# Router scores from per-chunk sums, and a new place for three pieces of work in an AdaLN block

## Chip, core and metric

The kernel runs on one core of a Trainium2 chip, as one program written engine by engine: TensorE (PE), VectorE (DVE), ScalarE (ACT), GpSimd (POOL) and SyncE (SP, which issues nearly all DMAs). Each engine runs its own list in order; semaphores are the only ties between the lists. The metric is device time in microseconds (us) of one execution.

## What is computed

A transformer block with adaptive layer norm, on x of 2 batches x 2048 tokens x 256 features:

```python
mod = (silu(c) @ wmod)                     # sa, ca, ga, sb, cb, gb; 256 columns each, per batch
h = layernorm(x) * (1 + ca) + sa
x = x + ga * linear_attention(h)           # 16 heads of 16, rope, elu+1 features, W_out
h = layernorm(x) * (1 + cb) + sb           # "h2"
scores = mean_over_tokens(h) @ Wr + br     # 8 experts
e = argmax(scores)                         # one expert for the whole batch
x = x + gb * (relu(h @ W1[e] + b1[e]) @ W2[e] + b2[e])
```

Linear attention needs, over all tokens, the sum of key features times values; here it is taken as key features times the normalised x, and W_v is applied afterwards. The gates ga and gb are kept at least 0.25 away from zero. All results are float32 in accuracy: large products are split in a high and a low part and run in three passes.

## The kernel before, in words

Each batch `b` is cut into `NC` = 4 chunks `c` of 512 tokens. For a chunk, `norm_stats` (DVE) takes mean and variance, `norm` (POOL, L391) makes from them the inverse deviation `rstd` and the offset `nmr` in four tiny instructions (L396 to L404 for the first norm, L406 to L412 for the second), `normalise_first` (ACT, L561) writes the normalised rows `xhat`, `turn` (PE, L1107) transposes them into PSUM, and `modulate` (ACT, L572) scales and shifts them into `hfull` (and `hhi` for a split chunk). `h_low` (POOL, L414) makes the low part. Then come, for keys, `k_product` (PE), `k_products` (DVE, L806, the two rope products), `k_rope` (POOL, L437, their difference and sum, L440 and L441), `k_exp` (ACT, L613, L616 and L617) and `k_feature` (DVE, L823, L828, the tile `kf`); for queries `q_product`, `q_products` (L798, L799), `q_rope` (L424, L425), `q_exp` (L610, L611) and `q_feature` (L804). Last, `kth` (PE, L1207, line L1213) adds the chunk's key features times `xhat` into `psG`: these are the key sums. The key sums of chunk c - 1 stand behind the q product of chunk c.

While batch 1 goes through its chunks, batch 0's second norm (h2) is finished beside it: `normalise` (ACT, L552, line L557) and `modulate(1, ...)` (L584), whose second output adds up each chunk's h2 over tokens into `hsum`, one column for each of the two halves of the features and each chunk. When all four columns stand, the router chooses the expert: `route_mean` (DVE, L832: L835 sums the columns into `hsr`, L837 divides by 2048 into `hmean`), `route_scores` (PE, L1148, line L1154: two matmuls of `hmean` with `Wr`), `route_index` (DVE, L839: bias, maximum, index `topi`). SP reads the index and loads that expert's weights; ACT and POOL split them (L643, L446) for `hidden(0)`, the first product of the expert part (PE, L1089 into `psT`), which stands right behind the last key sums of batch 1. From there on the expert part of both batches fills the rest, 64 steps of `hidden` and `project`; the router of batch 1 runs inside it, at step 12.

The order of work on every engine is written out by hand: the loops over `b` and `c` at L477 to L497 (POOL), L665 to L686 (ACT), L968 to L1006 (DVE) and L1331 to L1358 (PE), with conditions such as `(b, c) == (0, 1)` that put a piece at one place. There is no scheduler. A few lines that set the waits:

```python
def normalise_first(b, c):                       # ACT, waits for POOL's offset of this chunk
    act_e.wait_ge(s_nmr, 2 * ON_ACT.index((b, c)) + 2)
...
def q_product(b, c):                             # PE, psQ is free once DVE has read the chunk before
    if c >= 1:
        pe.wait_ge(s_qm, b * NC + c)
...
def h2_high():                                   # ACT, L602, ahead of the last keys of batch 1
    act_e.wait_ge(s_q, B * NC)
```

Of the kernel before, what the change touches and what calls it, by code (L numbers as in the profile page):

```python
# [31 lines left out]
P = 128  # L32
# [33 lines left out]
def build(nc, x, wqk, wv, wout, wr, br, w1, b1t, w2, b2, c_t, wmod, eye, ropeq, ropek, mask_kv, mask_h, out):  # L66
    with ExitStack() as ctx:
# [20 lines left out]
        hsr = sb("hsr", [P, KD])  # L88
        hmean = sb("hmean", [P, KD])
# [113 lines left out]
        s_hm = sem("hmean_ready")  # L203
# [178 lines left out]
        def _(pool):  # L382
# [94 lines left out]
            for b in range(B):  # L477

                for c in range(NC):
                    if b >= 1 and c == 0:  # L480
                        k_rope(b, c)
                        h_low(b, c + 1)
                        norm(1, b - 1, 2)
                    else:
                        if b >= 1 and c == 1:
                            norm(1, b - 1, 3)
                        if c + 1 < NC:
                            h_low(b, c + 1)
                        if (b, c) == (0, 1):
                            norm(0, b, 3)  # L490
                        k_rope(b, c)
                    if (b, c) == (B - 1, NC - 1):
                        for f in range(LEAD - 1):
                            w1_low(0, f)
                    if (b, c) != (B - 1, NC - 1):
                        q_rope(b, c)
                    if b + 1 < B and c == 2:  # L497
                        norm(0, b + 1, 0)
# [47 lines left out]
        def _(act_e):  # L546
# [25 lines left out]
            def modulate(n, b, c):  # L572
# [9 lines left out]
                else:  # L582
                    for k in range(KD):
                        last = act_e.activation(h2T[:, b, k, toks(c)], turn_ps(n, b, c)[:, k, :], ACT.Identity,  # L584
                                                bias=modcol[:, b, SB, k:k + 1], scale=modcol[:, b, CB, k:k + 1],
                                                accum_out=hsum[:, k, c:c + 1])
# [78 lines left out]
            for b in range(B):  # L665

                for c in range(NC):
# [6 lines left out]
                    if b >= 1 and c == 2:  # L674
                        normalise(b - 1, 3)
                    if c >= 1:
                        q_exp(b, c - 1)
                    if b >= 1 and c == 1:
                        modulate(1, b - 1, 2)
                    if (b, c) == (0, 1):  # L680
                        normalise_first(b, 3)
# [4 lines left out]
                    k_exp(b, c)  # L686
                if b == B - 1:
# [67 lines left out]
        def _(dve):  # L755
# [76 lines left out]
            def route_mean(b):  # L832

                dve.wait_ge(s_hT[1], b * NC + NC)
                dve.tensor_reduce(hsr[:], hsum[:], AX.X, ALU.add).then_inc(s_hsr, 1)  # L835
                dve.wait_ge(s_hsr, 3 * b + 1)
                dve.tensor_scalar(hmean[:], hsr[:], 1.0 / T, None, ALU.mult).then_inc(s_hm, 1)  # L837

            def route_index(b):  # L839
# [3 lines left out]
                dve.tensor_tensor(score[:], route_ps(b)[0:1, 0, 0:E], br_sb[:], ALU.add).then_inc(s_hsr, 1)  # L843
                dve.wait_ge(s_hsr, 3 * b + 2)
                dve.max(top8[:], score[:]).then_inc(s_hsr, 1)
                dve.wait_ge(s_hsr, 3 * b + 3)
# [121 lines left out]
            for b in range(B):  # L968

                for c in range(NC):  # L970
                    if c == NC - 1 and b >= 1:
                        route_index(b - 1)
# [20 lines left out]
                    if c == 2 and b >= 1:  # L993
                        route_mean(b - 1)
# [58 lines left out]
            for t in range(B * NG):  # L1053
# [12 lines left out]
                if t == TURN2[NC - 1] + 1:  # L1066
                    route_mean(B - 1)
# [15 lines left out]
        def _(pe):  # L1083
# [64 lines left out]
            def route_scores(b):  # L1148
                pe.wait_ge(s_hm, b + 1)
# [3 lines left out]
                for k in range(KD):  # L1153
                    mm = pe.matmul(route_ps(b)[0:1, 0, 0:E], hmean[:, k:k + 1], wr_sb[:, k, :],  # L1154
                                   start=(k == 0), stop=(k == KD - 1))
# [175 lines left out]
            for b in range(B):  # L1331

                for c in range(NC):
# [4 lines left out]
                    if (b, c) not in EARLY:  # L1338
                        k_product(b, c)
                        if c + 1 < NC:  # L1340
# [5 lines left out]
                    q_product(b, c)  # L1346
                    if b >= 1 and c == 0:
# [124 lines left out]
```

## Time and profile before

| | us |
|---|---|
| median of 3 runs | 347.72 |
| the three runs | 347.64, 347.72, 348.44 |
| the profiled execution, its own time | 348.37 |
| its span, first to last instruction | 346.6 |
| PE busy in the span | 335.9 (97%) |
| DVE busy | 252.4 (73%) |
| POOL busy | 172.1 (50%) |
| ACT busy | 157.4 (45%) |

The profile is that of one execution; times in its views count from the first instruction of the span, and 1.8 us of the execution's own time lie outside it. A busy share says little by itself: PE is close to full over the whole span, so what can change the time are the few places at which PE stands still or runs at a lower clock, and what the other engines do just before them.

### The profile page before, as it was taken

To read this page: it belongs to the slowest core of one execution; us is meant where nothing else is said; L and a number is where in the kernel's file an instruction comes from. 1 tells how busy PE (TensorE), PEld (TensorE's weight loads), DVE (VectorE), ACT (ScalarE), POOL (GpSimd) and SP (SyncE) were. 2 spreads that over 40 slices of the span, in tenths; PEclk is the share of its full clock that TensorE was granted. 3 is DMA by queue.
4 is the path that set the end of the run, shared out by engine and by line. 5 is a ranking of instruction groups with operands and counts; after the bars stand their busy time and mean duration, and the time that the engine had idled before them with its cause. 6 is when DMAs were issued, how large, how long until landed. Compare 5 with 4: busy or idle time off the path is not lost.

```text
span 346.6 us, 5211 instructions
## 1 busy us (share of the span) xinstructions
PE 335.9 (97%) x1938; PEld 282.1 (81%) x1938; DVE 252.4 (73%) x422; ACT 157.4 (45%) x274; POOL 172.1 (50%) x181
## 2 busy tenths in 40 slices
PE   8999899999999979999999999999999999999996
PEld 4767677789788958788999898888888888888895
DVE  4599897698686776778896744738998587494752
ACT  1565845465898855235496422233443222222220
POOL 2449686289885973478994103007993220020200
PEclk9999999999999989999999999999999999999999
DMA  7992000000000024000000063100101001010011
GB/s 264 381 358 72 0 2 0 1 3 2 1 0 2 0 90 169 0 3 0 2 0 3 0 203 117 62 0 0 61 2 61 3 0 61 2 61 0 2 61 61
DMA packets 14890, 18.27 MB, mean 53 GB/s; under 512 B 1554, under 2 KB 12946, under 8 KB 14866
## 3 DMA queue, kind: packets, MB, share of 16 engines
q1 hardware_dynamic: 14066, 16.90, 14.6%
q10 hardware_dynamic: 800, 1.05, 0.9%
q8 instruction: 15, 0.25, 0.3%
q14 instruction: 9, 0.07, 0.1%
HBM read 13.76 MB, written 4.19 MB: 52 GB/s over the span
## 4 chain that ended last, share of the span: by engine, by line
PE 74%; POOL 8%; ACT 6%; DVE 5%; DMA 3%; issue 2%; SPq 1%; ACTq 0%; DVEq 0%; POOLq 0%
PE psT L1089 26%; PE psK L1089 7%; PE psG L1213 6%; PE psQ L1089 5%; PE psG L1305 4%; PE psK L1305 3%; PE psQ L1305 3%; DMA xres<-x 3%; PE psG L1307 2%; POOL qs L434 2%; PE psG L1265 2%; PE psQ L1265 2%; PE psK L1307 2%; PE psQ L1307 2%; PE psK L1243 2%
## 5 line engine op out<-in xcount | busy, mean ns | idle before, releaser
L659 ACT ACTIVATE act<-psT,b1c 128x512 f32<-128x512 f32 x64 | 43.8, 687 | 99.5 <-PE psT L1089 85.5
L467 POOL TENSOR_TENSOR xres<-xres,gb_b 128x1024 f32<-128x1024 f32 x8 | 20.3, 2534 | 100.4 <-PE psK L1307 39.5
L920 DVE CAST a_late<-act 128x512 fp32r<-128x512 f32 x32 | 25.4, 793 | 23.7 <-ACT act L659 23.7
L1089 PE MATMUL psT<-h2hi_even,w1split 128*128 128x512 f32 x128 | 35.9, 401 | 0.0
L1089 PE MATMUL psT<-h2hi_odd,w1split 128*128 128x512 f32 x128 | 35.2, 396 | 0.0
L1213 PE MATMUL psG<-xhat,kf 128*128 128x259 f32 x128 | 29.2, 382 | 1.3 <-DVE kf L828 0.9
L920 DVE CAST a<-act 128x512 fp32r<-128x512 f32 x32 | 17.6, 550 | 17.5 <-ACT act L659 17.3
L1213 PEld LDWEIGHTS psG<-xhat,kf 128*128 128x128 f32 x128 | 24.0, 189 | 6.7 <-issue 1.7
L922 DVE TENSOR_TENSOR a_late<-act,a_late 128x512 fp32r<-128x512 f32 x32 | 25.9, 810 | 1.1
L922 DVE TENSOR_TENSOR a<-act,a 128x512 fp32r<-128x512 f32 x32 | 24.8, 775 | 1.1
L1089 PEld LDWEIGHTS psT<-h2hi_even,w1split 128*128 128x128 f32 x128 | 22.0, 188 | 4.3 <-issue 0.4
L776 DVE BATCH_NORM_STATS2 stats<-xres 128x6 f32<-128x256 f32 x64 | 22.4, 411 | 3.8 <-DMA xres<-x 3.8
L1089 PEld LDWEIGHTS psT<-h2hi_odd,w1split 128*128 128x128 f32 x128 | 21.8, 188 | 3.8
L424 POOL TENSOR_TENSOR tq<-tq,uq 128x512 f32<-128x512 f32 x8 | 12.5, 1567 | 18.1 <-DVE uq L799 18.1
L446 POOL TENSOR_TENSOR w1split<-rawcat,w1split 128x256 fp32r<-128x256 f32 x16 | 16.4, 1035 | 7.2 <-ACT w1split L643 7.2
L1089 PE MATMUL psT<-h2lo_even,w1split 128*128 128x512 f32 x64 | 19.9, 391 | 0.0
L1089 PE MATMUL psT<-h2lo_odd,w1split 128*128 128x512 f32 x64 | 19.8, 391 | 0.0
L568 ACT ACTIVATE xhat<-xres,nmr,rstd 128x256 f32<-128x256 f32 x28 | 14.5, 592 | 6.2 <-POOL nmr L404 6.2
L828 DVE SCALAR_TENSOR_TENSOR kf<-uk,tk 128x1024 f32<-128x1024 f32 (+1 forms) x10 | 11.7, 1170 | 7.7 <-ACT tk L617 7.7
L434 POOL TENSOR_TENSOR qs<-qf,tk 128x1024 f32<-128x1024 f32 x5 | 12.2, 2432 | 9.5 <-ACT tk L626 9.5
L804 DVE SCALAR_TENSOR_TENSOR qf<-uq,tq 128x1024 f32<-128x1024 f32 x8 | 12.7, 1588 | 5.1 <-ACT tq L611 5.1
L456 POOL TENSOR_TENSOR w2split<-rawcat,w2split 128x256 fp32r<-128x256 f32 x16 | 15.3, 965 | 0.0
(194 smaller groups left out, 852.0 us busy)
## 6 DMA issues: line engine op xcount, KB each, us to landing
rawcat<-w SPq DMA_DIRECT2D x4, 1024.0 KB, 7.3
xres<-x SPq DMA_DIRECT2D x7, 512.0 KB, 9.2
out<-xres SPq DMA_DIRECT2D x7, 512.0 KB, 2.9
rq<-ropeq SPq DMA_DIRECT2D x4, 512.0 KB, 9.9
rawcat<-wmod SPq DMA_DIRECT2D x1, 768.0 KB, 8.1
xres<-x ACTq DMA_DIRECT2D x1, 512.0 KB, 3.8
rawcat<-wmod SPq DMA_DIRECT2D x1, 512.0 KB, 5.4
h2T<-wqk ACTq DMA_DIRECT2D x1, 512.0 KB, 6.5
```

Source lines behind the costliest of these rows:

```text
L434: pool.tensor_tensor(qs[c % 2][:], qf[:, :, toks(c)], rwide[c % 2].unsqueeze(1).to_broadcast([P, 2, CH]), ALU.mult).then_inc(s_qs, 1)
L446: pool.tensor_tensor(w1split[:, f, 1, :, :], w1raw[:, :, at], w1split[:, f, 0, :, :].bitcast(F32), ALU.subtract).then_inc(s_w1, 1)
L456: pool.tensor_tensor(w2lo[:, f, :], w2raw[:, f, :], w2hi[:, f, :].bitcast(F32), ALU.subtract).then_inc(s_w2, 1)
L467: pool.tensor_tensor(v, v, gb_b2[:].unsqueeze(1).to_broadcast([P, TPC, D]), ALU.add).then_inc(s_xb, 1)
L659: act_e.activation(act[t % 2][:], psT[:, t % 2, :], ACT.Relu, bias=b1c[:, b, f:f + 1]).then_inc(s_act, 1)
L776: last = dve.bn_stats(stats[:, i, r, :], xres[:, b, TPC * c + r, :])
L920: dve.tensor_copy(ahi[t % RING], act[t % 2][:]).then_inc(s_ahi, 1)
L922: dve.tensor_tensor(alo[t % RING], act[t % 2][:], ahi[t % RING].bitcast(F32), ALU.subtract).then_inc(s_a, 1)
L1089: mm = pe.matmul(ps, lhs[k][a], rhs[k][r], start=first and j == 0, stop=last and j == len(passes) - 1, skip_group_check=shared)
L1213: mm = pe.matmul(psG[:, f, 0:D + 3], kf[c % 2][:, r, f * P:(f + 1) * P], xhat[c][:, r, :], start=(c == 0 and r == 0), stop=(c == NC - 1 an ...
L1305: pe.matmul(ps, ahi[t % RING][:, at], w2split[:, f, :, :].rearrange("p a n -> p (a n)"), start=(f == 0), stop=False, skip_group_check=True)
L1307: mm = pe.matmul(ps[:, 0:D], alo[t % RING][:, at], w2hi[:, f, :], start=False, stop=(f == NF - 1), skip_group_check=True)
```

## The change

Three things are done. The router's two DVE instructions that summed the columns and divided go away: PE multiplies each of the eight columns of `hsum` with its half of `Wr` and adds them up in PSUM (8 matmuls for 2), and the division by 2048 moves into the instruction that adds the bias. `route_index` moves from chunk 3 of the DVE list to chunk 2. In batch 0, the first norm of chunk 3 moves behind the key work of chunk 1: `norm(0, 0, 3)` behind `k_rope(0, 1)` on POOL, `normalise_first(0, 3)` behind `k_exp(0, 1)` on ACT with `q_exp(0, 1)` right after it, and `turn(0, 0, 3)` behind `q_product(0, 2)` on PE, so still ahead of the key sums of chunk 1. In batch 1, the h2 normalisation of chunk 3 of batch 0 moves on ACT from behind `modulate(0, 1, 3)` to behind `q_exp(1, 0)`, a chunk sooner. The new wait in `modulate` keeps `hsum` from being overwritten by batch 1 before batch 0's scores are taken.

```diff
                         if c + 1 < NC:
                             h_low(b, c + 1)
+                        k_rope(b, c)
                         if (b, c) == (0, 1):
                             norm(0, b, 3)
-                        k_rope(b, c)
...
                 else:
+                    if b >= 1 and c == 0:
+                        act_e.wait_ge(s_rt, b)
...
-                    if b >= 1 and c == 2:
-                        normalise(b - 1, 3)
-                    if c >= 1:
+                    if c >= 1 and (b, c) != (0, 2):
                         q_exp(b, c - 1)
                     if b >= 1 and c == 1:
+                        normalise(b - 1, 3)
                         modulate(1, b - 1, 2)
-                    if (b, c) == (0, 1):
-                        normalise_first(b, 3)
...
                     k_exp(b, c)
+                    if (b, c) == (0, 1):
+                        normalise_first(b, 3)
+                        q_exp(b, c)
...
-            def route_mean(b):
-
-                dve.wait_ge(s_hT[1], b * NC + NC)
-                dve.tensor_reduce(hsr[:], hsum[:], AX.X, ALU.add).then_inc(s_hsr, 1)
-                dve.wait_ge(s_hsr, 3 * b + 1)
-                dve.tensor_scalar(hmean[:], hsr[:], 1.0 / T, None, ALU.mult).then_inc(s_hm, 1)
-
...
-                dve.tensor_tensor(score[:], route_ps(b)[0:1, 0, 0:E], br_sb[:], ALU.add).then_inc(s_hsr, 1)
...
+                dve.scalar_tensor_tensor(score[:], route_ps(b)[0:1, 0, 0:E], 1.0 / T, br_sb[:], ALU.mult,
+                                         ALU.add).then_inc(s_hsr, 1)
...
-                    if c == NC - 1 and b >= 1:
-                        route_index(b - 1)
...
                     if c == 2 and b >= 1:
-                        route_mean(b - 1)
+                        route_index(b - 1)
...
-                if t == TURN2[NC - 1] + 1:
-                    route_mean(B - 1)
...
-                pe.wait_ge(s_hm, b + 1)
+                pe.wait_ge(s_hT[1], b * NC + NC)
...
                 for k in range(KD):
-                    mm = pe.matmul(route_ps(b)[0:1, 0, 0:E], hmean[:, k:k + 1], wr_sb[:, k, :],
-                                   start=(k == 0), stop=(k == KD - 1))
+                    for c in range(NC):
+                        mm = pe.matmul(route_ps(b)[0:1, 0, 0:E], hsum[:, k, c:c + 1], wr_sb[:, k, :],
+                                       start=(k == 0 and c == 0), stop=(k == KD - 1 and c == NC - 1))
...
                         k_product(b, c)
-                        if c + 1 < NC:
+                        if c + 1 < NC and (b, c) != (0, 2):
                             turn(0, b, c + 1)
...
                     q_product(b, c)
+                    if (b, c) == (0, 2):
+                        turn(0, b, c + 1)
```

On three engines the order at the places in question reads as follows. POOL in batch 0, from the low part of chunk 2 (`hlo`) to the rope sum of the queries of chunk 1 (`tq`); before:

```order
L419 TENSOR_TENSOR hlo<-hfull,hhi 128x1024
L396 TENSOR_TENSOR vare<-mv,consts 128x4
L398 TENSOR_TENSOR rstd<-vare,consts 128x4
L402 TENSOR_TENSOR mrs<-mv,rstd 128x4
L404 TENSOR_TENSOR nmr<-consts,mrs 128x4
L440 TENSOR_TENSOR tk<-tk,uk 128x4x128
L441 TENSOR_TENSOR tk<-tk,uk 128x4x128
L424 TENSOR_TENSOR tq<-tq,uq 128x512
```

and now:

```order
L416 TENSOR_TENSOR hlo<-hfull,hhi 128x1024
L437 TENSOR_TENSOR tk<-tk,uk 128x4x128
L438 TENSOR_TENSOR tk<-tk,uk 128x4x128
L393 TENSOR_TENSOR vare<-mv,consts 128x4
L395 TENSOR_TENSOR rstd<-vare,consts 128x4
L399 TENSOR_TENSOR mrs<-mv,rstd 128x4
L401 TENSOR_TENSOR nmr<-consts,mrs 128x4
L421 TENSOR_TENSOR tq<-tq,uq 128x512
```

The two rope instructions of the keys of chunk 1 (`tk`) have passed the four of chunk 3's norm.

ACT in batch 1, from the h2 normalisation of chunk 2 (the rows that write `h2T` from `xres`, whose space is used for it) to the exponentials of the queries of chunk 1; before:

```order
L557 ACTIVATE h2T<-xres,nmr,rstd 128x256 x4
L610 ACTIVATE uq<-tq 128x1024
L611 ACTIVATE tq<-tq 128x1024
L584 ACTIVATE h2T,hsum<-psT,modcol 128x512 x2
L616 ACTIVATE uk<-tk 128x1024
L617 ACTIVATE tk<-tk 128x1024
L580 ACTIVATE hfull<-psT,modcol 128x512 x2
L580 ACTIVATE hhi<-psT,modcol 128x512 x2
L557 ACTIVATE h2T<-xres,nmr,rstd 128x256 x4
L610 ACTIVATE uq<-tq 128x1024
L611 ACTIVATE tq<-tq 128x1024
```

and now:

```order
L554 ACTIVATE h2T<-xres,nmr,rstd 128x256 x4
L609 ACTIVATE uq<-tq 128x1024
L610 ACTIVATE tq<-tq 128x1024
L554 ACTIVATE h2T<-xres,nmr,rstd 128x256 x4
L583 ACTIVATE h2T,hsum<-psT,modcol 128x512 x2
L615 ACTIVATE uk<-tk 128x1024
L616 ACTIVATE tk<-tk 128x1024
L577 ACTIVATE hfull<-psT,modcol 128x512 x2
L577 ACTIVATE hhi<-psT,modcol 128x512 x2
L609 ACTIVATE uq<-tq 128x1024
L610 ACTIVATE tq<-tq 128x1024
```

The second group of four has moved up past five groups: it now stands ahead of chunk 1's keys, and no longer ahead of chunk 1's queries.

DVE in batch 1, from the query feature of chunk 1 to the key products of chunk 3; before:

```order
L804 SCALAR_TENSOR_TENSOR qf<-uq,tq 128x2x512
L798 TENSOR_TENSOR tq<-psQ,rq 128x1024
L799 TENSOR_TENSOR uq<-psQ,rq 128x1024
L835 TENSOR_REDUCE hsr<-hsum 128x2
L837 TENSOR_SCALAR hmean<-hsr 128x2
L828 SCALAR_TENSOR_TENSOR kf<-uk,tk 128x1024
L843 TENSOR_TENSOR score<-psT,br_sb 1x8
L845 MAX top<-score 1x8
L849 MAX_INDEX topi<-top,score 1x8
L820 TENSOR_TENSOR tk<-psK,rk 128x512
```

and now:

```order
L803 SCALAR_TENSOR_TENSOR qf<-uq,tq 128x2x512
L797 TENSOR_TENSOR tq<-psQ,rq 128x1024
L798 TENSOR_TENSOR uq<-psQ,rq 128x1024
L835 SCALAR_TENSOR_TENSOR score<-psT,br_sb 1x8
L838 MAX top<-score 1x8
L842 MAX_INDEX topi<-top,score 1x8
L827 SCALAR_TENSOR_TENSOR kf<-uk,tk 128x1024
L819 TENSOR_TENSOR tk<-psK,rk 128x512
```

The two mean instructions are gone, and the choice of the expert stands ahead of chunk 2's key feature.

## Rows read from the trace of the kernel before

**Rows 1.** PE's waits: line, releaser, us in total, times, longest.
```profile
PE psT L1154 <- DVE hmean L837: 2.1, 1, 2.1
```

**Rows 2.** The chain that ended last, batch 1: start us, us, what.
```profile
114.12 1.96 ACT h2T L557 x4
...
121.23 1.13 DVE uq L799
...
122.47 1.28 DVE hmean L837
...
123.79 0.25 PE psT L1154 x4
124.04 4.46 PE psQ L1089 x12
128.49 7.00 PE psG L1213 x32
```

**Rows 3.** Windows of PE: busy (instructions), granted clock, DMA.
```profile
40.00:41.50 1.50, 0.55 (x3) 1.00 0.00 0
...
125.50:126.50 1.00, 1.00 (x4) 0.50 0.00 0
```

**Rows 4.** Timeline of POOL, ACT, DVE in batch 1: start us, us, what [idle before].
```profile
107.58 0.78 ACT L584 ACTIVATE h2T<-psT,modcol 128x512 f32<-128x512 f32 x1 [1.12 <-PE psT L1121]
...
117.53 1.27 POOL L440 TENSOR_TENSOR tk<-tk,uk 128x512 f32<-128x512 f32 x1
...
118.00 1.87 DVE L804 SCALAR_TENSOR_TENSOR qf<-uq,tq 128x1024 f32<-128x1024 f32 x1 [1.64 <-ACT tq L611]
...
122.44 1.27 POOL L424 TENSOR_TENSOR tq<-tq,uq 128x512 f32<-128x512 f32 x1 [1.41 <-DVE uq L799]
123.67 2.33 POOL L425 TENSOR_TENSOR tq<-tq,uq 128x512 f32<-128x512 f32 x1
126.65 0.74 POOL L440 TENSOR_TENSOR tk<-tk,uk 128x256 f32<-128x256 f32 x1 [0.65 <-DVE uk L821]
...
128.59 1.06 ACT L606 ACTIVATE h2hi_even<-h2T 128x1024 fp32r<-128x1024 f32 x1 [0.55 <-PE psQ L1089]
...
123.65 1.21 DVE L828 SCALAR_TENSOR_TENSOR kf<-uk,tk 128x1024 f32<-128x1024 f32 x1
...
130.79 0.69 DVE L828 SCALAR_TENSOR_TENSOR kf<-uk,tk 128x512 f32<-128x512 f32 x1 [3.02 <-ACT tk L617]
```

**Rows 5.** One line, L1154: duration ns min/median/max, first and last start, form.
```profile
L1154 PE MATMUL psT<-wr_sb,hmean x4: 171/172/173, 123.8 to 123.9; 128*1 128x8 f32 x4
```

**Rows 6.** The chain that ended last, batch 0: start us, us, what.
```profile
31.56 1.15 POOL vare L396
...
32.78 1.03 POOL rstd L398
...
34.36 1.25 POOL tk L440
35.61 1.69 POOL tk L441
...
39.37 1.97 DVE kf L828
```

**Rows 7.** Timeline of DVE, ACT and PE in batch 0.
```profile
31.30 1.34 DVE L804 SCALAR_TENSOR_TENSOR qf<-uq,tq 128x1024 f32<-128x1024 f32 x1 [0.47 <-ACT tq L611]
...
35.16 2.69 DVE L862 SCALAR_TENSOR_TENSOR gate<-qf 64x512 f32<-64x512 f32 x2
...
34.40 2.08 ACT L568 ACTIVATE xhat<-xres,nmr,rstd 128x256 f32<-128x256 f32 x4 [3.13 <-POOL nmr L404]
37.33 1.06 ACT L616 ACTIVATE uk<-tk 128x1024 f32<-128x1024 f32 x1 [0.85 <-POOL tk L441]
...
36.53 1.09 PE L1121 MATMUL psT<-ident,xhat 128*128 128x128 f32 x8 [0.67 <-ACT xhat L568]
...
41.38 0.92 PE L1213 MATMUL psG<-xhat,kf 128*128 128x259 f32 x3 [0.95 <-DVE kf L828]
```

More of the change, by code:

```diff
@@ L87, in build @@
         hsum = sb("hsum", [P, KD, NC])
-        hsr = sb("hsr", [P, KD])
-        hmean = sb("hmean", [P, KD])
         score = sb("score", [1, E])
@@ L202, in build @@
         s_hsr = sem("route_chain")
-        s_hm = sem("hmean_ready")
         s_rt = sem("route_scores_in_psum")
@@ L842, in route_index @@
                 dve.wait_ge(s_const[CWR], 32)
-                dve.tensor_tensor(score[:], route_ps(b)[0:1, 0, 0:E], br_sb[:], ALU.add).then_inc(s_hsr, 1)
-                dve.wait_ge(s_hsr, 3 * b + 2)
+                dve.scalar_tensor_tensor(score[:], route_ps(b)[0:1, 0, 0:E], 1.0 / T, br_sb[:], ALU.mult,
+                                         ALU.add).then_inc(s_hsr, 1)
+                dve.wait_ge(s_hsr, 2 * b + 1)
                 dve.max(top8[:], score[:]).then_inc(s_hsr, 1)
-                dve.wait_ge(s_hsr, 3 * b + 3)
+                dve.wait_ge(s_hsr, 2 * b + 2)
                 if b >= 1:
```

## The prediction, made before the change was run

> **What bounds the kernel.** The page comes first: PE is busy 97% of the span, so only PE's few gaps and its clock can move the end. The list of PE's waits then shows one gap over 1 us in the middle of the work: the router's two matmuls waited 2.1 us for `hmean` [rows 1]. The chain of waits shows what it does to the end [rows 2]: `hmean` is its link at 122.47, then come the router's matmuls, the q product of chunk 3, the key sums of chunks 2 and 3, and from 135.49 on, right behind them, the expert part, which is PE in nearly every row. What PE gains or loses ahead of 135.49 therefore reaches the end in full. The windows by clock give the second half of the gap's price: at 125.5 to 126.5, behind it, PE was granted 0.50, that is 1.2 of its 2.4 GHz; behind the gap of 0.95 us at 40.4 to 41.4 the clock was still 1.00 [rows 3, 7].
>
> A third thing is read from the timelines: DVE and POOL get in each other's way. `hmean`, two columns wide, took 1.28 us, from 122.47 until POOL's query rotation of 122.44 had ended [rows 2, 4]. In batch 0 POOL's `vare`, four columns, asked for at the end of the low part, took 1.15 us and ended just behind DVE's L804 (31.30 + 1.34 = 32.64); the second key rotation took 1.69 us against 1.25 of the first, and two gate products 2.69 [rows 6, 7]. The two engines take turns, one instruction each, whenever DVE reads two operands from SBUF.
>
> **Batch 1, the route and the earlier normalisation.** Removed are a sum and `hmean`. But the gap does not end where the router's products could start: the q product behind them needs chunk 2's query products read by DVE, and these ended at 121.23 + 1.13 = 122.36. If they stay there, of the 2.1 us some 1.4 go.
>
> They should come sooner. The normalisation of 1.96 us stood right ahead of chunk 1's query exponentials [rows 2]; it now stands ahead of `modulate`, where ACT was idle for 1.12 [rows 4], so the keys of chunk 1 come 1.96 - 1.12 = 0.84 later. Their key feature then falls behind a query rotation of 1.27 that already runs, by an estimated 0.4 more. DVE had 1.64 idle ahead of chunk 1's query feature [rows 4], so it arrives there 1.64 - 1.25, about 0.4, sooner, at 117.6. POOL's key rotation began at 117.53 before and made the query feature wait until 118.80; now both ask within 0.1 of each other. The rotation also waits for the key products that end just ahead of the query feature on DVE's own list, so I put DVE first, which saves 0.75 of the feature's 1.87. Query products: 122.36 - 1.15 = 121.2.
>
> PE comes free at 123.79 - 2.14 = 121.65. Four of the router's matmul records took 0.25 with 0.17 for one, so each further one costs 0.026 [rows 2, 5]; sixteen hold PE for about 0.45. The q product starts at 122.1 and, at full clock, takes 2.9 (in batch 0: from 37.5, behind the transposes, to 41.38 - 0.95 = 40.43 [rows 7]), against 4.46 here. It ends at 125.0 instead of 128.49.
>
> Not all of these 3.5 us stay, since the key sums wait next. Those of chunk 2 need its key feature, which ended at 123.65 + 1.21 = 124.86. The query rotation now starts at 121.25 and holds POOL until 123.75; the feature follows it and ends at 124.9, as before. So key sums of chunk 2: 125.0 to 128.5 (half of 7.00). Those of chunk 3 need the first half of its key feature, begun at 130.79 [rows 4]. DVE's key products follow the feature directly, without the 0.5 of score and index between (estimate: the rotation at 126.65 starts 1.79 behind 124.86, and two products of a half take 1.3 of it). POOL's two rotations of 0.74 then end at 127.6 instead of 128.1. ACT's `h2_high`, which stood 0.55 waiting for the slow q product, is out of the way by 126.8, its own chain having moved with the rotation. The exponentials take 130.79 - (128.59 + 1.06) = 1.1, to 128.75; POOL's second half holds the pair until 129.0; feature 0.6: 129.6. Key sums: 129.6 + 3.5 = 133.1, against 135.49: **-2.3 us**. Bounds: with the key rotation first, the query products end at 122.5 and the same walk gives 134.4, -1.1; more than -2.4 needs an earlier key feature of chunk 2, which nothing here gives.
>
> What is moved past what: the choice of the expert passes chunk 2's key feature on DVE. DVE waits there for the router's matmuls until 122.1; behind it stand only that feature, which is held by POOL until 123.75, and what follows it. The bias instruction in its new form is in no row; even at the 1.28 of `hmean` it ends ahead of 123.75, so 0. The index is ready some 2.5 us sooner, SP has nothing else in its list there, and the two weight loads move with it, by at least what `hidden(0)` moves.
>
> **Batch 1's own router**, at step 12 of a full PE: 12 more records at 0.026, **+0.3 us** (at most 12 x 0.25 / 4 = 0.75). Its mean on DVE was off the path: 0.
>
> **Batch 0.** The key rotations of chunk 1 follow the low part: L804 holds the pair until 32.64, 1.25 each, to 35.0 instead of 37.3. Exponentials 39.37 - 37.33 = 2.0: the key feature may start at 37.1 instead of 39.37, and that is the part's purpose. But PE's transposes of chunk 3 still stand ahead of these key sums, and their norm is now the later one. From 35.0 it needs 1.8 or 1.9 alone (`rstd` to the next rotation 34.36 - 32.78 = 1.58, and `vare`). It meets the two gate products, asked for from 35.16 on, and so its last instruction comes no sooner than 37.1, when the key feature asks too. If the feature goes first, it holds the pair for 1.2 [rows 4] and the offset is ready at 38.3, or at 38.6 where the second gate product holds the feature off until 37.4. Normalised rows 2.08 later, at 40.4 to 40.7; transposes 0.9; key sums at 41.3 to 41.6, against 41.38: **+0.1 us** (-0.1 to +0.2). If the offset goes first it is ready at 37.3 and the key sums start at 40.4: -1.0. ACT's query exponentials and `modulate` behind it end before the key sums do, so they add nothing. No DMA is moved.
>
> The Trainium skill, SBUF — State Buffer, section "Who interferes with whom", has it that a DVE instruction with two SBUF inputs and a GpSimd instruction that reads SBUF exclude each other, the first to issue keeping the shared pair to its end. By that rule `rstd` keeps it for its whole 1.03, the second gate product comes behind it, and the offset is ready at the later end, 38.6. If `rstd` let go after reading, it would be 38.3. The turns in rows 6 and 7 agree with the rule for long instructions; for `rstd` no row tells which.
>
> **Sum.** -2.3 + 0.3 + 0.1 = -1.9 on the profiled execution's own 348.37: **346.5 us**. That execution lies 0.65 over the median of 347.72, as does one of the three runs; if in the other two the clock fell less, they had up to 1.5 less to regain at the q product. Against the median the forecast is -1.2 us, or 0.35%. A change under 0.3%, 1.04 us, can hardly be told from none here.
>
> **Rivals.** (a) *The clock falls in batch 0 instead.* The q product of chunk 2 now follows its key product at 35.86 (36.53 - 0.67) and ends at 38.75; PE then waits for the transposes until 40.4 to 40.7. The two gaps of 0.67 and 0.95 become one of 1.7 to 1.9, which is nearer to the 2.1 behind which the clock was halved than to the 0.95 behind which it was not. Price: what the slow stretch took from a q product, 4.46 - 2.9 = 1.5, so 348.0, slower than the median. It decides if a gap of some 1.8 is enough. For it speaks the length; against it that the runs before differ by 0.7, as if even 2.1 did not always cost the full price, and that the transposes follow at once. (b) *The key rotation takes the pair first* at 117.6: -1.1 for -2.3, so 347.7, no change. Against it: the rotation waits for the key products too. (c) *The offset beats the key feature* at 37.1: a further -1.1, 345.4, and the gap of (a) shrinks to 0.9. Against it: the gate products stand before it. (d) *The clock falls at the key sums of chunk 3*, behind the new gap of 1.1 (128.5 to 129.6): +1.5, 348.0. That gap lies near the 0.95 that cost nothing. With (a) it would be 349.5.
>
> **Chances.** Forecast 0.42, (a) 0.36, (b) 0.08, (c) 0.08, (d) alone or with (a) 0.06. The forecast has a spread of some 0.5 us around 346.5, so about two thirds of it lie beyond 0.3%; with (c) that makes faster 0.36. (a) and (b) mostly read as no change: same 0.54. (d) with (a), and the upper part of (a), give slower 0.10. The range goes from (c) to a little over (a): 345.4 to 348.3.
>
> **What would show it.** Right: PE's wait for DVE at the router gone, the q product of chunk 3 taking 2.9, a wait of about 1.1 for `kf` ahead of chunk 3's key sums, and these ending 11.5 us behind chunk 3's key product (135.49 - 121.65 = 13.8 before); in batch 0 a single PE gap of 1.7 to 1.9 for `xhat`, with key sums at 41.3 to 41.6. Wrong: a granted clock of 0.50 behind that gap (a), a query feature of 1.9 behind a key rotation (b), key sums of chunk 1 at 40.4 (c), a slow stretch from 129.6 on (d), or a PE wait for the expert's weights.

## The result and the profile after

The changed kernel takes 346.70 us (median of 5 runs, 346.40 to 346.77), beside 348.24 for the kernel before in the same runs (347.64 to 348.50). The ratio is 0.9961, with a 95% interval of 0.9947 to 0.9974: faster by 0.39%. The profiled execution took 346.7, with a span of 344.8; that of before had 348.37 and 346.6. The two profiles thus differ by 1.8 us in the span, and the medians by 1.5. Times below are in each kernel's own span.

The list of PE's waits, after (columns as in [rows 1]):

```profile
PE psT L1110 <- ACT xhat L565: 1.2, 2, 0.8
PE psG L1203 <- DVE kf L827: 1.1, 1, 1.1
PE psT L1124 <- ACT hfull L577: 0.5, 1, 0.5
```

The 2.1 us for `hmean` [rows 1] are gone and no wait for the router has come in their place. New are 0.5 for `hfull`, the modulated rows that `modulate` writes, and 1.1 for the key feature in batch 1. Before, PE waited 0.95 for a key feature too, but in batch 0, ahead of the key sums of chunk 1 [rows 7]; that wait is gone.

The timeline in batch 1, after: PE, then DVE, then POOL. What answers to it of before is in [rows 2, 4].

```profile
120.94 0.40 PE L1078 MATMUL psK<-wqk_lo,hhi 128*128 128x256 f32 x2
121.27 0.55 PE L1144 MATMUL psT<-wr_sb,hsum 128*1 128x8 f32 x16
121.75 0.74 PE L1078 MATMUL psQ<-hhi,wqk_hi 128*128 128x512 f32 x2
...
124.19 0.63 PE L1078 MATMUL psQ<-hlo,wqk_hi 128*128 128x512 f32 x2
124.74 3.77 PE L1203 MATMUL psG<-xhat,kf 128*128 128x259 f32 x16
129.63 3.77 PE L1203 MATMUL psG<-xhat,kf 128*128 128x259 f32 x16 [1.12 <-DVE kf L827]
...
117.30 1.21 DVE L803 SCALAR_TENSOR_TENSOR qf<-uq,tq 128x1024 f32<-128x1024 f32 x1
...
121.85 0.15 DVE L835 SCALAR_TENSOR_TENSOR score<-psT,br_sb 1x8 f32<-1x8 f32 x1 [0.86 <-PE psT L1144]
...
123.06 1.62 DVE L827 SCALAR_TENSOR_TENSOR kf<-uk,tk 128x1024 f32<-128x1024 f32 x1 [0.60 <-ACT tk L616]
...
128.88 0.69 DVE L827 SCALAR_TENSOR_TENSOR kf<-uk,tk 128x512 f32<-128x512 f32 x1 [1.58 <-ACT tk L616]
...
117.45 2.21 POOL L437 TENSOR_TENSOR tk<-tk,uk 128x512 f32<-128x512 f32 x1
```

The router's sixteen records (the eight matmuls of the edit) follow the last key products, which end at 120.94 + 0.40 = 121.34, without a gap. The query feature went first at 117.30 (it took the pair, in the prediction's words), so it lasted 1.21 where it had lasted 1.87 [rows 4], and POOL's key rotation, asked for at 117.45, waited behind it (2.21 for 1.27). The q product of chunk 3 takes 2.9 us again, from 121.75 to about 124.7; before it took 4.46 [rows 2]. Windows of PE (busy, granted clock, DMA) show the clock behind the router and behind the new gap at 128.5:

```profile
121.80:124.60 2.80, 2.80 (x13) 1.00 0.16 25
...
129.70:133.30 3.60, 3.60 (x17) 1.00 0.44 142
```

It is at its full 2.4 GHz in both, where [rows 3] had 1.2. The key sums of chunk 3 end at 129.63 + 3.77 = 133.40, against 135.49; behind them come 344.8 - 133.4 = 211.4 us, against 346.6 - 135.5 = 211.1.

The chain that ended last in batch 0, after:

```profile
35.44 1.47 POOL rstd L395
...
37.25 0.20 POOL nmr L401
...
37.45 2.20 POOL tq L421
39.66 1.69 POOL tq L422
...
42.33 1.04 ACT tq L610
43.37 1.35 ACT hfull L577 x2
...
44.76 1.03 PE psT L1124 x4
```

and its timeline, DVE, ACT and PE:

```profile
35.32 1.39 DVE L855 SCALAR_TENSOR_TENSOR gate<-qf 64x512 f32<-64x512 f32 x2
37.27 1.25 DVE L827 SCALAR_TENSOR_TENSOR kf<-uk,tk 128x1024 f32<-128x1024 f32 x1 [0.56 <-ACT tk L616]
...
37.49 2.08 ACT L565 ACTIVATE xhat<-xres,nmr,rstd 128x256 f32<-128x256 f32 x4 [0.25 <-POOL nmr L401]
...
39.62 1.09 PE L1110 MATMUL psT<-ident,xhat 128*128 128x128 f32 x8 [0.79 <-ACT xhat L565]
40.55 3.67 PE L1203 MATMUL psG<-xhat,kf 128*128 128x259 f32 x16
44.76 1.03 PE L1124 MATMUL psT<-wv_sb,modcol 128*2 128x256 f32 x4 [0.54 <-ACT hfull L577]
```

The two profiles also differ ahead of everything that was moved. The query feature of chunk 0 of batch 0 starts at 31.30 before [rows 7] and at 31.45 after:

```profile
31.45 1.34 DVE L803 SCALAR_TENSOR_TENSOR qf<-uq,tq 128x1024 f32<-128x1024 f32 x1 [0.47 <-ACT tq L610]
```

In the profiles of the twelve experiments it starts between 31.23 and 31.51, and the difference goes with none of the edits. Where two profiles are compared, times are therefore also counted from this start, called the mark.

The key sums of chunk 1 start at 40.55 instead of 41.38 [rows 7], 0.83 sooner, or 0.98 from the mark. Of that, 0.54 go into a new wait right behind them, and the last key products of batch 1 start 0.31 sooner, or 0.46 from the mark: at 120.94, where before there was

```profile
121.25 0.39 PE L1089 MATMUL psK<-wqk_lo,hhi 128*128 128x256 f32 x2
```

The whole span: 0.46 from batch 0, less 0.15 for the later start; 1.78 in batch 1, from the start of these last key products to the end of the key sums (135.49 - 121.25 = 14.24 before, 133.40 - 120.94 = 12.46 after); and 0.3 lost at the end: 1.8 in all.

### The profile page after: what moved, and what is told of

Same layout as the page of the kernel before. It is cut to its first block, busy times and chain, and to the rows that moved or that the text cites. A ratio compares the mean times of both kernels' runs of the same rounds, so it can differ in the third digit from the quotient of the medians.

```text
span 344.8 us, 5255 instructions
## 1 busy us (share of the span) xinstructions
PE 334.9 (97%) x1962; PEld 280.7 (81%) x1962; DVE 251.7 (73%) x418; ACT 157.5 (46%) x274; POOL 172.2 (50%) x181
## 4 chain that ended last, share of the span: by engine, by line
PE 68%; POOL 11%; ACT 8%; DVE 5%; issue 3%; DMA 3%; SPq 1%; DVEq 0%; ACTq 0%; POOLq 0%
PE psT L1078 26%; PE psK L1078 7%; PE psG L1295 4%; PE psQ L1078 3%; PE psK L1295 3%; PE psQ L1295 3%; PE psG L1203 3%; DMA xres<-x 3%; PE psG L1297 2%; POOL qs L431 2%; PE psG L1255 2%; PE psQ L1255 2%; PE psK L1297 2%; PE psQ L1297 2%; PE psK L1233 2%
## 5 line engine op out<-in xcount | busy, mean ns | idle before, releaser
L827 DVE SCALAR_TENSOR_TENSOR kf<-uk,tk 128x1024 f32<-128x1024 f32 (+1 forms) x10 | 12.5, 1246 | 6.4 <-ACT tk L616 6.4
L437 POOL TENSOR_TENSOR tk<-tk,uk 128x512 f32<-128x512 f32 (+1 forms) x10 | 13.6, 1362 | 4.3 <-DVE uk L820 4.2
```

## The experiments

The theory: the time comes from batch 1, where the gap went and the clock stayed up; batch 0 gives little. The main question is which edit does it, since the router's edit and the moved normalisation both shorten the same gap.

**The router's edit alone.** The kernel before, with the sum and the mean out, eight matmuls for two, and the expert chosen sooner:

```diff
-                dve.tensor_scalar(hmean[:], hsr[:], 1.0 / T, None, ALU.mult).then_inc(s_hm, 1)
...
-                pe.wait_ge(s_hm, b + 1)
+                pe.wait_ge(s_hT[1], b * NC + NC)
...
+                    for c in range(NC):
+                        mm = pe.matmul(route_ps(b)[0:1, 0, 0:E], hsum[:, k, c:c + 1], wr_sb[:, k, :],
```

> The kernel before with the router part alone (sums straight to PE, choice of the expert in chunk 2). Theory: the two DVE instructions were the gap, and the clock's fall behind it only followed from it. The router's matmuls then run at 121.7 (times of the profile before), the q product of chunk 3 waits until 122.4 for the query products, takes 2.9 at full clock, and key sums of chunk 3 start at about 130.2 instead of 132.0; with 0.3 lost at step 12 this is -1.4 us, ratio 0.996. Rival 1, the moved normalisation is what counts: the query products stay where they were, the key feature of chunk 3 too (130.8), so -0.9 + 0.3, ratio 0.998. Rival 2, the parts add up and this is all of the change in batch 1: -1.8.

Measured: 347.84 (347.76 to 347.98), ratio 0.9991 [0.9982, 1.0000]. Its timeline of PE:

```profile
122.63 0.73 PE L1081 MATMUL psQ<-hhi,wqk_hi 128*128 128x512 f32 x2 [0.30 <-DVE uq L801]
...
131.05 3.77 PE L1206 MATMUL psG<-xhat,kf 128*128 128x259 f32 x16 [1.84 <-DVE kf L830]
```

The theory's -1.4 did not come; the -0.6 of rival 1 did. The gap shrank to 0.30 and the clock stayed at 1.00, but what PE won beyond the clock came back as a wait of 1.84 for chunk 3's key feature. That feature hangs on DVE, POOL and ACT, not on PE, and the route alone does not bring it sooner. Beyond the clock, a gain of PE alone does not reach the end here.

**The moved normalisation alone.**

```diff
-                    if b >= 1 and c == 2:
-                        normalise(b - 1, 3)
...
                     if b >= 1 and c == 1:
+                        normalise(b - 1, 3)
                         modulate(1, b - 1, 2)
```

> The kernel before with the h2 normalisation of chunk 3 sooner, alone. Theory: the query products end at about 121.2 instead of 122.4, the mean is asked for 1.1 sooner but waits again for a query rotation of POOL, so the router's matmuls run at about 122.6 behind a gap of 1.0, and no stretch at half clock follows; -1.5 to -2.0 us with nothing lost at step 12, ratio 0.995. Then the parts of batch 1 do not add up, each takes the same gap. Rival: the gap before the router keeps its 2.1, the clock falls as before, -0.5, ratio 0.9985.

Measured: 346.96 (346.88 to 347.27), ratio 0.9966 [0.9952, 0.9979]. Its timeline of PE:

```profile
122.80 0.24 PE L1153 MATMUL psT<-wr_sb,hmean 128*1 128x8 f32 x4 [1.08 <-DVE hmean L836]
...
130.28 3.77 PE L1212 MATMUL psG<-xhat,kf 128*128 128x259 f32 x16 [0.73 <-DVE kf L827]
```

Four moved instructions of ACT give most of the change's gain: 1.48 of 1.54 us by the medians, 1.6 of 1.95 by the profiles' spans from the mark. The gap for `hmean` is halved, the clock stays up, and chunk 3's key sums start 0.8 sooner than with the route alone (0.6 from the mark).

**Batch 0's part alone** (`k_rope` ahead of `norm`, the turn of chunk 3 behind `q_product`, ACT's list to match):

```diff
+                        k_rope(b, c)
                         if (b, c) == (0, 1):
                             norm(0, b, 3)
-                        k_rope(b, c)
...
+                    if (b, c) == (0, 2):
+                        turn(0, b, c + 1)
```

> The kernel before with the batch 0 part alone. Theory from the changed kernel's trace: the offset of chunk 3 is ready at about 37.4, the key sums of chunk 1 start 0.8 to 1.0 sooner, and 0.5 of it goes to a new wait of PE for hfull of chunk 3: -0.3 to -0.5 us, ratio 0.9988. The gap at the router and the clock's fall stay. Rival, the prediction's own term: key sums at 41.3 to 41.6, +0.1, ratio 1.000.

Measured: 347.71 (347.16 to 348.12), ratio 0.9983 [0.9974, 0.9992]. The waits for `hmean` (2.15) and `hfull` (0.5) are both there. Its 11 executions fall into two groups by their mean granted clock: five at 0.994 or 0.995 took 347.92 to 348.12, six at 0.998 or more took 347.16 to 347.71. The kernel before does the same over the 72 executions timed beside these experiments: 43 at 0.994 or 0.995, 348.17 to 348.72, and 29 at 0.998 or more, 347.39 to 348.49, whose medians are 348.49 and 347.93. The two groups of before overlap, so the clock is not all of their spread. Behind the same 2.1 us gap the clock falls in some executions and not in others. Against the 27 of before that were timed beside this run, batch 0's part gains 0.5 in either group: 347.5 for 348.0, and 348.0 for 348.5, by their medians.

**Products put into the gap.** If the fall is the price, filling the gap takes it away, without any other edit. The kernel before with four products of no use ahead of the router's wait:

```diff
+                    pe.wait_ge(s_hT[1], b * NC + NC)
+                    for _ in range(4):
+                        pe.matmul(psT[:, 1, :], wv_sb[:, 0, 0:P], h2T[:, b, 0, 0:CH], start=True, stop=True)
                 pe.wait_ge(s_hm, b + 1)
```

> The kernel before with four products of 512 columns into an unused half of psT just ahead of the router's wait; their result is never read. They fill some 2 us of PE's gap and change no wait. Theory: the clock then stays at 1.00, the q product of chunk 3 takes 2.9 instead of 4.5, and the key sums of chunk 3, bound by their key feature at about 130.9, end 1.0 sooner: -1.0 us, ratio 0.997. Rival: the clock falls in spite of the work, or the key feature moves with nothing: 0, ratio 1.000. A second rival: all of 1.5 comes back, ratio 0.9957.

Measured: 348.15 (348.05 to 348.40), ratio 0.9996 [0.9987, 1.0005]. The four took 3.5 us, more than the gap, and held the router until 125.22. The q product then ran at full clock, but ended where the slow one had ended. The clock followed the theory; the size could not be read. So, with `range(2)`:

> The kernel before with two filling products instead of four, which end ahead of the mean (four lasted 3.4 us and held up the router by 1.5). Theory: the gap shrinks to some 0.4, the clock stays at 1.00 in every execution, and all times lie at the low end of the kernel before, 347.3 to 347.5, within 0.3 of each other; ratio about 0.997. Rival: the spread of the kernel before has another cause; it stays at 1 us with the gap filled.

Measured: 347.50 (347.40 to 347.70), ratio 0.9981 [0.9972, 0.9990]. Its timeline of PE:

```profile
123.80 0.24 PE L1157 MATMUL psT<-wr_sb,hmean 128*1 128x8 f32 x4 [0.42 <-DVE hmean L837]
...
130.90 3.77 PE L1216 MATMUL psG<-xhat,kf 128*128 128x259 f32 x16 [0.35 <-DVE kf L828]
```

The router starts at the very place where it started before (123.79), so nothing but the clock has changed, and the kernel is 0.9 us faster; all 11 executions lie within 0.3 and none has a mean clock under 0.998. The fall is shown as a cause, at 0.9 us of the median.

**The division taken out of the gap.** The kernel before with two products of the sum, and 1/T in the bias instruction:

```diff
-                dve.tensor_reduce(hsr[:], hsum[:], AX.X, ALU.add).then_inc(s_hsr, 1)
-                dve.wait_ge(s_hsr, 3 * b + 1)
-                dve.tensor_scalar(hmean[:], hsr[:], 1.0 / T, None, ALU.mult).then_inc(s_hm, 1)
+                dve.tensor_reduce(hsr[:], hsum[:], AX.X, ALU.add).then_inc(s_hm, 1)
```

> The kernel before with hmean alone taken out: the sum stays on DVE, PE multiplies it as it is, and the division by 2048 goes into the bias instruction, as in the change. Theory: hmean stood in the path because it waited for POOL's query rotation; without it the router's matmuls run at 122.6 instead of 123.8, the gap is 0.9, the clock stays, and the key sums of chunk 3 start when their key feature is ready, as in the router part alone (131); no 0.3 at step 12: 347.4 to 347.6, spread under 0.4, ratio 0.9975. Rival: the wait at the router has another cause than hmean; gap, spread and time as before.

Measured: 347.48 (347.39 to 347.71), ratio 0.9978 [0.9969, 0.9987]. Its timeline of PE and DVE:

```profile
122.71 0.25 PE L1153 MATMUL psT<-wr_sb,hsr 128*1 128x8 f32 x4 [0.85 <-DVE hsr L835]
...
131.06 3.77 PE L1212 MATMUL psG<-xhat,kf 128*128 128x259 f32 x16 [1.60 <-DVE kf L828]
...
122.50 0.15 DVE L835 TENSOR_REDUCE hsr<-hsum 128x2 f32<-128x8 f32 x1
```

The gap of 2.1 was 1.3 of `hmean`, standing behind POOL's rotation, and 0.8 of the query products. Without the first the time is that of the kernel with two fillers to 0.02 us, though PE's work ahead of the key sums ends 1.1 sooner: again only the clock counts, and the rest goes to the wait for the key feature.

**Everything but batch 0's part** (the first two edits together):

> The changed kernel with the batch 0 part taken back, so router part and moved normalisation together. Theory: -1.2 us against the kernel before, what the moved normalisation alone gave (the router part adds 0.3 at step 12 and takes 0.3 to 0.5 off the key feature of chunk 3), ratio 0.9965; the change is then this plus -0.3 to -0.5 from batch 0. Rival: the parts add up, -0.6 and -1.5: -2.1, ratio 0.994.

Measured: 346.84 (346.82 to 346.96), ratio 0.9960 [0.9947, 0.9973], with chunk 3's key sums from 129.86 to 133.63. Batch 0's part brings these 0.23 sooner (133.40) and the medians, which are from different sets of runs, 0.14 lower. But this profile started early, with the mark at 31.23 for 31.45; counted from it, batch 0's part is worth 0.45, which agrees with the 0.5 of its run alone. About half of the 0.98 at the key sums of chunk 1 is lost on the way.

**A later offset in batch 0.** The prediction's rival (a) asked whether a long gap there halves the clock. One more power ahead of chunk 3's `rstd`, its result overwritten, makes the gap longer:

```diff
+                    if (b, c) == (0, 3):
+                        for _ in range(1):
+                            pool.tensor_tensor(mrs[:, NC + c, :], vare[:, i, :], consts[:, 1, :], ALU.pow)
```

> The changed kernel with one more power instruction of POOL ahead of chunk 3's inverse deviation in batch 0, into a place that is overwritten later; it makes the offset about 1 us later, so that the key feature of chunk 1 takes the pair first. It plays rival (a): PE's single gap in batch 0 grows from 0.8 to about 2.1 us. Theory: key sums of chunk 1 at about 41.9 instead of 40.6, +0.8 to +1.0 us against the changed kernel, and where the clock falls behind the gap, 1.0 to 1.5 more in those executions, so their times spread by about 1 us as those of the kernel before do, while the changed kernel's spread by 0.4. Rival: the clock never falls in batch 0; times stay within 0.4 and ratio to the kernel before is about 0.998.

Measured: 348.40 (347.55 to 349.53), ratio 1.0003 [0.9988, 1.0018], in two clusters: six executions of 347.55 to 347.74 with a mean clock of 1.00, and six of 349.06 to 349.53 with 0.993 to 0.995. The profiled one is of the second. Its timeline of PE:

```profile
41.17 1.31 PE L1113 MATMUL psT<-ident,xhat 128*128 128x128 f32 x8 [2.50 <-ACT xhat L568]
42.27 5.18 PE L1206 MATMUL psG<-xhat,kf 128*128 128x259 f32 x16
```

A window of PE behind the gap (busy, granted clock, DMA):

```profile
41.80:43.80 2.00, 2.00 (x9) 0.53 0.00 0
```

The key sums take 5.18 for 3.67. The rival's mechanism is real, and its price of 1.5 is close to the 1.66 between the clusters' medians (349.30 and 347.64). Here it came behind a gap of 2.5, and by the mean clock in half of the executions; what a gap between 0.79 and 2.5 does at this place was not tried.

The same trace shows, in POOL and DVE, what the power does to DVE:

```profile
36.72 1.00 POOL L398 TENSOR_TENSOR rstd<-vare,consts 128x4 f32<-128x4 f32 x1
37.80 0.60 POOL L402 TENSOR_TENSOR mrs<-mv,rstd 128x4 f32<-128x4 f32 x1
...
37.12 1.23 DVE L830 SCALAR_TENSOR_TENSOR kf<-uk,tk 128x1024 f32<-128x1024 f32 x1 [0.56 <-ACT tk L619]
```

The key feature began inside the power `rstd` and was not held up by it (1.23). The short `mrs`, begun while the feature ran, took 0.60 instead of 0.20 and ended just behind it.

**Mending the new wait of batch 0.** The changed kernel with the query exponentials of chunk 1 back behind `modulate`:

```diff
-                    if c >= 1 and (b, c) != (0, 2):
+                    if c >= 1:
                         q_exp(b, c - 1)
...
-                        q_exp(b, c)
```

> The changed kernel with the query exponentials of chunk 1 back behind modulate of chunk 3 in batch 0 (ACT), all else as changed. Theory: modulate then runs as soon as the transposes are done, at 40.6 to 42.0, PE's wait of 0.54 for hfull goes, the queries have slack: -0.5 us against the changed kernel, ratio to before 0.994 to 0.995. Rival: the wait is replaced by one for the query or key feature of chunk 2; no change against the changed kernel.

Measured: 347.00 (346.92 to 347.09), ratio 0.9964 [0.9951, 0.9977]: 0.3 slower than the changed kernel by the medians. The wait for `hfull` is gone, but later, on PE:

```profile
59.97 2.02 PE L1202 MATMUL psG<-xhat,kf 128*128 128x259 f32 x8 [0.47 <-DVE kf L826]
```

The last key sums of batch 0 end at 61.98 for 61.66 (54.66 + 7.01 in the changed kernel's chain), 0.5 later from the mark (31.25 for 31.45). The later exponentials make a later query feature, which begins at 43.98 and takes 1.95 behind a key rotation of POOL, for 43.40 and 1.50, and the query products, POOL's rotations and the last half of the key feature follow later. A second mend on top of it, moving the norm of batch 1's chunk 0 behind `k_rope` of chunk 3 on POOL:

```diff
+                    if b + 1 < B and c == NC - 1:
+                        norm(0, b + 1, 0)
...
-                    if b + 1 < B and c == 2:
-                        norm(0, b + 1, 0)
```

> The mended kernel (query exponentials of chunk 1 behind modulate in batch 0) with POOL's norm of batch 1's first chunk behind the key rotations of chunk 3 instead of ahead of them. Theory: the mend lost because the second half of chunk 3's key feature came at 59.9 and PE waited 0.47 for it, behind POOL; with the norm out of the way the second half's rotation starts before a query feature takes the pair, the feature is ready 0.5 sooner, and the key sums end at about 61.3 instead of 62.0: 346.2 to 346.4, ratio 0.994. Rival: normalise_first of batch 1 then waits for its offset and PE for its transposes; 346.8 to 347.

Measured: 347.76 (347.63 to 347.92), ratio 0.9984 [0.9975, 0.9993]. The theory fell. The half of the key feature comes no sooner, and the moved norm is late itself. Its timeline of POOL, PE and ACT:

```profile
55.16 1.93 POOL L437 TENSOR_TENSOR tk<-tk,uk 128x256 f32<-128x256 f32 x1
...
60.18 2.02 PE L1202 MATMUL psG<-xhat,kf 128*128 128x259 f32 x8 [0.47 <-DVE kf L826]
62.63 1.09 PE L1109 MATMUL psT<-ident,xhat 128*128 128x128 f32 x8 [0.44 <-ACT xhat L565]
...
60.50 2.08 ACT L565 ACTIVATE xhat<-xres,nmr,rstd 128x256 f32<-128x256 f32 x4 [1.10 <-POOL nmr L401]
```

The rotation of 1.93 is held by DVE's query feature and not by the norm, so moving the norm could not help.

**The sum back on DVE, without the division.** The changed kernel with one `tensor_reduce` and two products for each router:

```diff
+                dve.tensor_reduce(hsr[:], hsum[:], AX.X, ALU.add).then_inc(s_hm, 1)
...
-                    for c in range(NC):
-                        mm = pe.matmul(route_ps(b)[0:1, 0, 0:E], hsum[:, k, c:c + 1], wr_sb[:, k, :],
-                                       start=(k == 0 and c == 0), stop=(k == KD - 1 and c == NC - 1))
+                    mm = pe.matmul(route_ps(b)[0:1, 0, 0:E], hsr[:, k:k + 1], wr_sb[:, k, :],
+                                   start=(k == 0), stop=(k == KD - 1))
```

> The changed kernel with the sum over chunks back on DVE (without the division), two matmuls instead of eight for the router. Theory: the 12 records less save 0.3 us at step 12, and nothing in batch 1's first router, where the key feature of chunk 3 decides: 346.4, ratio 0.994 against 0.9961 for the change measured beside another set of runs. Rival: the sum delays the choice or the query products; as the changed kernel or slower.

Measured: 346.05 (345.93 to 346.18), ratio 0.9934 [0.9920, 0.9947], the fastest of all. Its timeline of PE:

```profile
121.11 0.25 PE L1153 MATMUL psT<-wr_sb,hsr 128*1 128x8 f32 x4
...
129.50 3.77 PE L1212 MATMUL psG<-xhat,kf 128*128 128x259 f32 x16 [1.13 <-DVE kf L829]
...
193.76 0.25 PE L1153 MATMUL psG<-wr_sb,hsr 128*1 128x8 f32 x4
```

and the router of the last batch in the timeline of the changed kernel, to compare:

```profile
193.88 0.55 PE L1144 MATMUL psG<-wr_sb,hsum 128*1 128x8 f32 x16
```

At the last router, where PE has no gap, 0.55 becomes 0.25, and that is 0.3 us of the end (from the key sums on, 344.4 - 133.27 = 211.1 against 211.4). In batch 1 nothing is won: the key sums wait 1.13 for their feature, and their start 0.13 sooner is that of the mark (31.32 for 31.45). The medians, from different sets of runs, differ by 0.65, of which 0.3 is thus placed and 0.13 is the start of the profiled execution; where the rest is from stays open. The same edit on the second mend:

> Both together: the moved norm and the mend, and the router's sum on DVE. Theory: 0.3 at step 12 and 0.3 to 0.5 in batch 0 off the changed kernel: 346.0, ratio 0.993. Rival: one of the two gains is lost to the other's timing of POOL and DVE; no better than the better of the two.

Measured: 347.15 (347.05 to 347.35), ratio 0.9967 [0.9955, 0.9979], 0.6 under the second mend, timed beside it. The spans of the two profiles differ by 0.5 (345.5 for 346.0), of which 0.18 lies ahead of the mark (31.30 for 31.48) and 0.3 is the edit's. That gain repeats; the mends stay losses, and the 346.0 that was expected did not come.

## Why the prediction came out as it did

The forecast was 346.5 with a range of 345.4 to 348.3, and 346.7 was measured: -1.8 us in the span for -1.9. Two of its three terms hold, one of them a size too large, and the third missed by the steps below. The errors, some 0.6 us each, are of opposite sign, so it is partly luck that the total is this close.

**Batch 1, -2.3 forecast, -1.8 measured: the mechanism as forecast, the size too large.** The query feature took the pair first, the router's records took 0.55, the q product ran at full clock, the wait for `kf` ahead of chunk 3's key sums was 1.1, and the choice of the expert cost DVE nothing (0.15 for the bias, and 0.60 idle behind it). The walk itself gives 135.49 - 133.1 = 2.39, put down as 2.3. The router's 0.45 for sixteen records is less than its own rate gives (0.17 + 15 x 0.026 = 0.56), but as the q product began 0.48 behind their start, this cost nothing. From the key products' end to the key sums' end there were 133.40 - 121.34 = 12.06 us for 11.45. Two terms were too small. Chunk 3's key sums take 3.77, not half of 7.00 (+0.27): sixteen take 3.67 at 40.55, and 3.77 here. And they started 8.29 behind the key products instead of 7.95 (+0.34), mainly because the rotation of chunk 3's keys began 1.50 behind chunk 2's feature where the working has 1.3.

**What made the gain was laid out too simply.** The prediction counts the gap and the clock as time that reaches the end until the key sums wait. The runs part these. With two fillers the median is 347.50, so the fall of the clock is 0.7 to 0.9 of it. The router's edit, on top of a clock that stays up, costs 0.3 (347.84), as its gap's end is given to the wait for `kf` and the last router is longer by twelve records. The moved normalisation beside it gives 1.0 (346.84), because it alone brings that feature sooner, and batch 0 gives 0.14 (346.70). These medians are from different sets of runs; the kernel before has 348.24 to 348.44 in them. For batch 0 the profiles from the mark (0.45) and its run alone (0.5) are the better measure.

**The last router, +0.3: right.** 0.55 for 0.25 in the records, 211.4 for 211.1 behind the key sums, and 0.3 back when the sum returned to DVE.

**Batch 0, +0.1 forecast, -0.5 measured from the mark: wrong in two steps.** The first is "If the feature goes first". The offset's last instruction and the key feature did come together, as the working has it for 37.1, but the feature did not go first. `nmr` ran from 37.25 to 37.45 and `kf` from 37.27 to 38.52: the offset slipped through beside the feature, which is rival (c)'s event, given 0.08. The five other runs with this place as in the change show the same order, `nmr` 0.01 to 0.03 ahead. Whether being so little ahead decided it, or how short `nmr` is, stays open; `mrs` in the run with the late offset, as short but begun behind `kf`, waited. The prediction also left open whether `rstd` keeps DVE out for its whole length. It spans 35.44 to 36.90, and the two gate products took 1.39 together from 35.32 on, where they had taken 2.69 [rows 7]: the second, to 36.71, ran inside `rstd` without a wait, as the key feature did in the run with the late offset. `rstd` therefore did not keep DVE out to its end. The Trainium skill, SBUF — State Buffer, section "Who interferes with whom", makes the shared pair an exclusive lock, and has the first to issue keep it for the whole instruction. The rotations agree with that (2.21 and 2.25 for 1.27), this power does not, and the measurement decides. The second step that failed is "ACT's query exponentials and `modulate` behind it end before the key sums do, so they add nothing". POOL's query rotations took 2.25 and 1.72 behind DVE's `kf` and `wout_g`, the exponentials came at 41.37, and `hfull` ended at 44.72, 0.5 behind the key sums. The new wait of 0.54 took back about half of what (c) had given.

**Rivals.** (a) did not come, as the gap was 0.79 and not 1.7 to 1.9; the experiment with the late offset shows its mechanism at 2.5 us and its price. (b) did not come: the feature was first by 0.15. (c) came, with 0.5 from the mark in place of 1.1, as the wait for `hfull` took the rest. (d) did not come: behind 1.12 the clock stayed at 1.00. The guess that the runs of before differ because "even 2.1 did not always cost the full price" is borne out by the filler, and by the grouping of the executions by their clock as far as the groups do not overlap.

## What to carry to other kernels

A gap on the busiest engine is worth what the next wait leaves of it: look for the next operand that comes late, ask which edit brings that one sooner, and try that edit alone; here four moved instructions gave most of the gain, and the longer edit of the router, taken by itself, 0.3 of loss at full clock. Where the runs of one kernel differ by 1 us and their mean clock differs too, price the clock by itself by filling the gap with products before anything is moved. Where two profiles differ by tenths of a us, look first whether they already differ ahead of the edit; here up to 0.28 did. Putting a sum of eight columns onto a full PE to spare a reduce of 0.15 on an idle DVE cost 0.3 here; what hurt was the division behind it.

## What the runs showed of the hardware

The clock's fall is not a matter of the gap's length alone. By the mean clock of the executions, it fell behind a gap of 2.1 us in 43 of 72, behind one of 2.5 in 6 of 12, and behind 1.84 (the route alone) and 1.60 (no division) in none of 11 each. When it fell, the work behind the gap took 1.5 us longer (4.46 for 2.9, and 5.18 for 3.67), of which a later wait can hide a part: 0.6 between the medians of the two groups of before, 1.66 between those of the run with the late offset.

A two-column `tensor_scalar` of DVE waited out POOL's rotation each time it met one (1.27 or 1.28 for `hmean`, before, in the run of batch 0's part and in that of the normalisation; 0.17 at the last router, where POOL stood idle), though it has a single operand in SBUF, so the prediction's "whenever DVE reads two operands from SBUF" is too narrow. The Trainium skill, SBUF — State Buffer, section "Who interferes with whom", counts `tensor_scalar` among the instructions that can take both port pairs, which agrees. POOL's power let a gate product of DVE run at full speed within its span, and once a key feature (1.23). POOL's four-column `nmr` of 0.20, begun 0.02 ahead of a key feature of DVE, ran beside it, and the feature took 1.25, 0.04 over its 1.21; the four-column `mrs`, begun 0.68 behind one, took 0.60.
